# One-hot blocks of an embedding lookup: ids read as three rows of 171, 513 columns written in one row

## The edit

Each block of ids is kept as three rows of 171 numbers with one unused number behind each row (pitch 172). The compare reads 3 x 171 and writes 513 columns in a row. The 513th repeats a sample, and TensorE reads 512 columns as before. The eighth table's blocks have 3 x 87 = 261 columns, of which 256 are read. ScalarE's blocks are read and written in the same shapes, and the ids are loaded as three rows each.

```diff
+ODD = 171
+B_ODD = 3 * ODD
+LATE = 3 * 87
-        onehot_ids = [sb(f"onehot_ids{i}", [P, B], i32) for i in range(3)]
+        onehot_ids = [sb(f"onehot_ids{i}", [P, 3, ODD + 1], i32) for i in range(3)]
-        onehot_dve = [sb(f"onehot_dve{i}", [P, B], f32r) for i in range(RING)]
-        onehot_act = [sb(f"onehot_act{i}", [P, B], f32r) for i in range(RING_ACT)]
-        distance = sb("distance", [P, B])
+        onehot_dve = [sb(f"onehot_dve{i}", [P, B_ODD], f32r) for i in range(RING)]
+        onehot_act = [sb(f"onehot_act{i}", [P, B_ODD], f32r) for i in range(RING_ACT)]
+        distance = sb("distance", [P, B_ODD])
         def block(ring, i):
-            return ring[0:PART, 0:B if i < n_onehot else (TILES - PARTLY_FROM) * P]
+            return ring[0:PART, 0:B_ODD if i < n_onehot else LATE]
         def ids_of(i):
-            return onehot_ids[i % 3][0:PART, (0 if i < n_onehot else PARTLY_FROM * P):B]
+            return onehot_ids[i % 3][0:PART, :, 0:ODD if i < n_onehot else LATE // 3]
-                sp.dma_start(onehot_ids[i % 3][:, :],
-                             ids_by_table[i:i + 1, :].to_broadcast([P, B])).then_inc(ids_loaded[i % 3], 16)
+                odd = ODD if i < n_onehot else LATE // 3
+                sp.dma_start(onehot_ids[i % 3][:, :, 0:odd],
+                             ids_by_table[i:i + 1, :, 0:odd].to_broadcast([P, 3, odd])).then_inc(ids_loaded[i % 3], 16)
-                        mm = nc.tensor.matmul(bank, part[i % 2][0:PART, c, :], block(x, i),
+                        mm = nc.tensor.matmul(bank, part[i % 2][0:PART, c, :], x[0:PART, 0:B if i < n_onehot else (TILES - PARTLY_FROM) * P],
+    ids_by_table = np.zeros((len(ONEHOT) + 1, 3, ODD), ids.dtype)
+    ids_by_table[:-1] = ids.T[ONEHOT][:, np.resize(sample, B_ODD)].reshape(-1, 3, ODD)
+    ids_by_table[-1, :, 0:LATE // 3] = ids.T[PARTLY][np.resize(sample[PARTLY_FROM:], LATE)].reshape(3, -1)
-        given("ids_by_table", ids.T[ONEHOT + [PARTLY]][:, sample.ravel()]),
+        given("ids_by_table", ids_by_table),
```

## The computation

```python
e = jnp.stack([tbl_0[ids[:, 0]], tbl_1[ids[:, 1]], ..., tbl_25[ids[:, 25]]], axis=1)
combined = jnp.concatenate([r_dense_features[:, None, :], e], axis=1)
interactions = jnp.einsum('bfd,bgd->bfg', combined, combined)
z = jnp.concatenate([r_dense_features, interactions[:, _TRIU_I, _TRIU_J]], axis=1)
h = jnp.concatenate([z, r_dense_features], axis=1)
h = jnp.maximum(h @ W_top1 + b_top1, 0.0)
h = jnp.maximum(h @ W_top2 + b_top2, 0.0)
y = h @ W_top3
```

## Baseline

| | before |
|---|---|
| time, median of 3 runs | 131.39 us (131.12 to 132.52) |
| profiled execution: time, span | 131.73 us, 129.9 us |
| busy: TensorE, ScalarE, VectorE, GpSimd | 105.5, 88.4, 78.9, 78.5 us |
| 74 gathers on GpSimd | 78.3 us, mean 1058 ns, median 944 ns, last start at 102.4 us |
| 60 one-hot compares on VectorE | 23.7 us, mean 463 ns |
| busy in 20 to 40 us: ScalarE, VectorE | 19.8, 16.2 us |
| DMA share in 10 to 40 us, by tens | 1.07, 0.89, 0.94 |
| granted TensorE clock in 80 to 90 and 90 to 100 us | 0.96, 0.87 |

### One profiled run, no edit

How to read it: one execution, slowest core, us unless ns; L and a number is a source line. 1 busy time by engine, 2 the same in 40 slices (tenths; PEclk the granted TensorE clock), 3 DMA queues, 4 the chain that set the end, 5 groups by cost and what they waited for, 6 DMA issues and landing times. The chain is left out here.

```text
span 129.9 us, 2056 instructions
## 1 busy us (share of the span) xinstructions
PE 105.5 (81%) x618; PEld 88.4 (68%) x618; DVE 78.9 (61%) x232; ACT 88.4 (68%) x210; POOL 78.5 (60%) x78
## 2 busy tenths in 40 slices
PE   6929983959989896877689999728999898896691
PEld 6917862738668576777577899515899668885670
DVE  5189529768969660757489995670047831878502
ACT  3057599999999973999989599553058944973130
POOL 1778877887878887877778878777778600000000
PEclk9996899999999999999999999997799999999999
DMA  1799999969899612211212112112212100000000
GB/s 52 228 254 311 268 357 259 262 172 228 247 268 334 150 39 49 61 49 52 58 43 66 40 40 59 42 43 64 52 51 62 42 20 0 0 5 0 0 0 1
DMA packets 6716, 14.06 MB, mean 108 GB/s; under 512 B 2217, under 2 KB 2986, under 8 KB 6706
## 3 DMA queue, kind: packets, MB, share of 16 engines
q1 hardware_dynamic: 4338, 9.08, 25.7%
q0 software_dynamic: 2368, 4.85, 13.9%
HBM read 13.93 MB, written 0.00 MB: 107 GB/s over the span
## 5 line engine op out<-in xcount | busy, mean ns | idle before, releaser
L418 POOL DMA_INDIRECT rows<-tbl,index x74 | 78.3, 1058 | 24.6 <-issue 21.9
L557 DVE COPY Z<-psum 32x56 f32<-32x56 f32 (+1 forms) x128 | 27.7, 216 | 21.9 <-PE psum L685 18.1
L426 ACT ACTIVATE XT<-psum 128x512 f32<-128x512 f32 (+2 forms) x34 | 32.6, 1060 | 4.6 <-PE psum L661 3.6
L685 PE MATMUL psum<-XT 128*128 128x112 f32 x256 | 31.2, 276 | 5.1 <-ACT XT L426 4.0
L426 ACT ACTIVATE Z<-psum 32x56 f32<-32x56 f32 (+1 forms) x128 | 26.4, 206 | 12.9 <-PE psum L685 10.1
L685 PEld LDWEIGHTS psum<-XT 128*128 128x128 f32 x256 | 29.7, 192 | 6.8 <-ACT XT L426 5.0
L527 DVE TENSOR_SCALAR onehot_dve<-onehot_ids,row_id 125x512 fp32r<-125x512 int32 (+1 forms) x60 | 23.7, 463 | 3.3 <-DMA onehot_ids<-ids_by_table 3.2
L643 PE MATMUL psum<-onehot_dve,table_hi 125*128 125x512 f32 (+1 forms) x60 | 19.3, 394 | 6.0 <-ACT table_hi L426 5.9
L643 PE MATMUL psum<-onehot_dve,table_lo 125*128 125x512 f32 (+1 forms) x60 | 20.0, 410 | 1.4 <-DVE table_lo L502 1.3
L643 PEld LDWEIGHTS psum<-onehot_dve,table_hi 125*128 125x128 f32 x60 | 10.7, 190 | 9.0 <-ACT table_hi L426 6.7
L661 PE MATMUL psum<-ident,rows 128*128 128x128 f32 x74 | 11.7, 276 | 5.8 <-DMA rows<-tbl,index 3.0
(11 more groups left out here) (43 smaller groups left out, 83.4 us busy)
## 6 DMA issues: line engine op xcount, KB each, us to landing
tables_raw<-tbl SPq DMA_DIRECT2D x4, 560.0 KB
onehot_ids<-ids_by_table SPq DMA_DIRECT2D x8, 256.0 KB, 6.7
tables_raw<-tbl SPq DMA_DIRECT2D x4, 448.0 KB
rows<-tbl,index POOLq DMA_INDIRECT x74, 2.6
w_raw<-w_pairs SPq DMA_DIRECT2D x1, 768.0 KB, 7.1
w1d<-w_dense SPq DMA_DIRECT2D x1, 512.0 KB, 6.1
w2s<-w SPq DMA_DIRECT2D x1, 512.0 KB
tables_raw<-tbl SPq DMA_DIRECT2D x4, 65.0 KB
```

Of the source, the lines that this page charges most:

```text
L418: pool.indirect_dma_start(rows[:, t % 2, k, :], None, tables[f], bass.IndirectOffsetOnAxis(ap=index[:, t, f:f + 1], axis=0),).then_inc(gat ...
L426: return nc.scalar.activation(dst, src, ACT.Copy)
L557: nc.vector.tensor_copy(*pair_block(batch, i, j)).then_inc(pairs_dve, 1)
L685: last = nc.tensor.matmul(psum[:, bank + q // 4, q % 4 * P:q % 4 * P + 4 * COLS], quad, quad[:, :, 0:COLS], start=True, stop=True)
```

## Expected

The lookup stage was to turn from bound by ScalarE to bound by VectorE, its delay carried on to 85 us: 131.4 + 3.4 for later lookups - 3.8 for the wait and clock = 131.0 us, range 128.8 to 133.7.

## Timing with the edit

Slower: a run takes 1.0% more time than it did.

With the change the kernel takes 132.54 us (median of 6 runs, 132.44 to 134.6) against 131.38 us before (median of 6, 130.5 to 132.52). The ratio is 1.0101, with a 95% interval of 1.0061 to 1.0142: about 1% slower. The profiled executions took 132.54 us (span 130.7) and 131.73 us (span 129.9), so the two spans differ by 0.8 us.

A forecast was written before the change was run, and what follows sets the result against it.

The forecast's parts named there:

- One column a step: One-hot compares on VectorE: one column a step in place of two, a block of 512 columns 0.64 us instead of 0.41.
- How late the lookups end: Lookup stage, first 47 us: turns from bound by ScalarE to bound by VectorE and ends some 3.4 us later.
- VectorE's waits for ScalarE: VectorE's waits in the lookups, 5.3 and 4.0 us: swallow part of about 12 us of added compares, not all usable.
- What comes back: TensorE's tail: 3.8 us return through freed gathers, from the 3.03 us wait and a likely part of the clock's loss.
- the wait at 88 us: TensorE's 3.03 us wait for gathered rows at 88.27 us: goes because the gathers run ahead.
- The clock's loss: TensorE's matmuls behind the wait for gathered rows, at a low granted clock: a likely part of 0.4 to 1.3 us returns.
- The gathers' lead: GpSimd's gathers, no longer held out by two-column compares: the row of gathers runs some 7 us ahead.
- The way to a slower kernel: Strongest slower case: block 0.68 us, lookups 5.5 us later, only the wait's 3.0 us return: 133.9 us; slower by over 1%, 0.33.

## Looking back

### Why the prediction was wrong

The prediction gave 131.0 us, a little faster; the kernel came out at 132.54, about 1% slower. The slower compares and the wait that goes were named rightly. The sum went wrong in both of its terms: the lookups' lateness was put at 3.4 us and was 5.6, the time that comes back at 3.8 and was 4.8, and the second was credited to the wrong cause. The two errors partly cancel.

**The main cause of the result.** Of each small table ScalarE makes a high part and VectorE a low part, and TensorE multiplies both with the one-hot blocks; these lookups end 5.6 us later, and only 4.8 us of that come back. The largest part of the lateness is the compares': VectorE takes one column a step in place of two, 0.665 us a block in place of 0.41, and from the third table's high part to the end of the lookups it takes 33.2 us in place of 29.7, 3.5 us more. The same stretch took 33.2 us in all five executions with this pace, and 29.6 with four rows of 128 ids, where a block took 0.41 us again. The other 2.1 us fall before the third table: about 1.1 because the first table's data land later, which goes with the loads of ids (ScalarE starts on them at 8.7 to 9.0 us in the four executions with ids in three pieces, at 8.0 in the two with the loads as before), and about 1.0 because TensorE ran at its low clock for longer. At 88 to 94 us, 3.2 come back where TensorE had waited for gathered rows, and 1.6 where it ran at its low clock behind the wait. Left over are 0.8 us in the profiled executions, and 1.01% (0.61 to 1.42%) in the timed ones. The sign is therefore not the compares' alone: with the ids loaded as one run to a partition and the compares as slow, the kernel took 131.62 us, a ratio of 1.0019 (0.9965 to 1.0073), which isn't told apart from the kernel before.

**One column a step: right.** The step from two columns to one was read from the durations before: 0.41 us for 512 columns against a subtraction with some 1.04 ns a column. The block was put at 0.64 us and came out at 0.665. The Trainium skill has the rule in "VectorE: DVE Perf Modes", section "Mode 2×_2P — use both read ports for one tensor": two elements a cycle need outermost counts that are even, or odd and equal for input and output. The traces agree: 3 rows into 513 columns, odd and unequal, ran at 0.665 us, 4 rows into 512, both even, at 0.41.

**How late the lookups end: mis-sized, and the step that failed.** The prediction took about 12 us more of compares against VectorE's waits for ScalarE and let 3.4 us be left, 0.3 of them for the loads of ids. VectorE's part was nearly right: 3.5 us where 3.1 had been left. From the third table on VectorE is never out of work and sets the pace: between the low parts of the fourth to the seventh table it needs 5.72, 6.64 and 6.63 us, where it had been 4.35, 5.81 and 5.78 behind ScalarE. What failed is the start of the lookups, for which nothing but the 0.3 was allowed and which cost 2.1. The first table's data came 1.07 us later, so its high part and the first products did; and TensorE then needed 6.42 us in place of 5.37 up to the transposes of the dense features, on which ScalarE waits before it goes on to the third table. Here TensorE never waited for a low part; its granted clock was 0.71 from 10 to 20 us, and 0.83 before the change. That the clock makes this difference is seen where the program is the same up to there: in the changed kernel with its last gather held back to 102.3 us the first high part started at 8.98 us, nearly as in the changed kernel itself (9.04), but the clock was back at 1.00 by 14 us, the transposes started at 15.37 us in place of 16.57, and the lookups ended 4.4 us late in place of 5.6. So the lateness is 4.4 to 5.6 us from one execution to another, and above the 3.4 in each of the five. Of VectorE's waits that were to swallow the rest, the one of 4.0 us still stood at 2.2: a wait in an early table can't be spent in a late one.

**What comes back: the right place, the wrong cause.** The prediction let the freed gathers take away the wait at 88 us, and gave 3.8 us for it, 3.0 for the wait and 0.8 for the clock; 4.8 came back, 3.2 and 1.6. The clock's loss was read as lying between 0.4 and 1.3 us, but these are the losses of two neighbouring stretches (0.04 and 0.13 of 10 us) and add up to 1.7. And the 1.6 is not sure: with four rows of 128 ids TensorE waited 1.59 us at this place, and the clock stayed at 1.00. As to the cause, TensorE now came to that point at 90.7 us, and the rows had landed by 88.3 even before the change. The wait would have gone without a single faster gather. With GpSimd held back so that its last gather started at 102.3 us, as before the change, the changed kernel took 132.29 us; with four gathers left out, so that the last started at 93.4, it took 132.45. Neither trace has a wait for gathered rows, and the stretch from the lookups' end to the pair products behind the second tile's first layer is as long in both (39.24 and 39.26 us, against 43.98 before the change). So the freed gathers are worth nothing here. In the kernel before, where the lookups are on time, leaving out the same four gathers gave 1.2% (0.4 to 2.1%), some 1.6 us. The benefit that was hoped for is real, but it needs lookups that end on time, and the same edit takes that away.

**The gathers' lead: mis-sized too.** It was put at 7 us, since a gather took 0.94 us beside a subtraction and 1.28 beside compares. The last gather started only 3.9 us sooner (98.5 against 102.4). The one gather that was read had started just before its subtraction. In the changed kernel a gather that started 0.37 us into a subtraction took 1.93 us, and one that started 0.97 us into one took 1.32, each about as long as the subtraction had left plus a gather. So subtractions hold gathers up as well, and went on doing so.

**The way to a slower kernel** in the prediction was lookups 5.5 us late and only 3.0 back, 133.9 us. That its 5.5 is close to the 5.6 of the profiled execution is luck: it came from a block of 0.68 us, while the block took 0.665 and the missing 2.1 us were lost before the third table. It also left out that the clock would come back, which is 1.6 us in the trace.

### What to carry to other kernels

Where one engine waits for the later of two others, a change that makes one sooner and the other later gains nothing from the first: compare the two arrival times at that wait, not the sum of what each saves. Before a stage is made slower, ask for each round of it by how much the engine's work exceeds that of the engine that sets the pace now; waits added up over the stage promise more than its last rounds can use. Look at the stage's start as well, for what else the edit moves there: here 2.1 of 5.6 us were lost before the third table, to data that landed later and to the clock. And to see whether an earlier arrival pays, move that arrival alone (idle work on the engine, or work left out) and look at the end.

### What the runs showed of the hardware that wasn't expected

A gather on GpSimd is held until the end of a VectorE subtraction of two SBUF tensors if it starts inside it. The gathers of 1.93 and 1.32 us started with 1.11 and 0.51 us of the subtraction left and took 0.99 and 0.38 us more than 0.94. The changed kernel has seven gathers that started 0.37 to 0.97 us into a subtraction of a table's low part, and all seven ended 0.81 to 0.82 us after that subtraction's end. In the kernel before, one that started 0.02 us ahead of a subtraction took 0.94; the subtraction wasn't held up by it either: it took 1.50 us, where one that began 0.06 us before the end of a gather (35.50 us in the changed kernel) took 1.48.

The Trainium skill says in "SBUF — State Buffer", section "SBUF: two separate sides", that VectorE and GpSimd share a pair of ports, that a VectorE operation takes it in a two-port mode, or with two SBUF inputs against a GpSimd operation that reads SBUF, and that whichever starts first has it for the whole instruction. These traces agree for a gather that starts inside; for the one that started just before they agree only in part, since the subtraction should then have waited. Beside compares of one column a step a gather took 0.94 us, which fits too.
